# Selective scan: the input term of 20 of 32 items on TensorE, its diagonals built by ScalarE

### Which function is being tuned?

```python
def _selective_scan(x, delta, Bm, Cm, A):
    h0 = jnp.zeros((x.shape[0], A.shape[0], A.shape[1]), x.dtype)

    def step(h, inp):
        xt, dt, bt, ct = inp
        A_bar = jnp.exp(dt[..., None] * A)
        h = A_bar * h + (dt * xt)[..., None] * bt[:, None, :]
        y = jnp.einsum('ben,bn->be', h, ct)
        return (h, y)
    ...
A = -jnp.exp(A_log)
delta = jax.nn.softplus(x @ wd1.T @ wd2.T + wd2_b)
Bm = x @ wb.T
Cm = x @ wc.T
y = _selective_scan(x, delta, Bm, Cm, A)
y = y + x * W_D
```

### What does the change do?

The states whose input term TensorE makes are 1, 2, 4, 5, 7, 8, 10, 11, 13 and 14 in place of 2, 5, 8, 11 and 14. The diagonal matrices, before one GpSimd selection over 128 x 1024 for each such state, become eight ScalarE copies of the identity for each state, scaled by a column of B. GpSimd keeps the products of 12 items. VectorE's and TensorE's code is unchanged.

```diff
-    by_tensor = [n % 3 == 2 for n in range(N)]
+    by_tensor = [n % 3 != 0 for n in range(N)]
...
         def _(pool):
...
-            def diagonal(m):
-                if m == 0:
-                    pool.wait_ge(s.b_read, 1)
-                if m >= 2:
-
-                    pool.wait_ge(s.turned_bu, NT * (m - 1))
-                pool.affine_select(out=diag[:, m % 2], in_=b_tok[:, :, diagonals[m]:diagonals[m] + 1].to_broadcast([128, CHUNKS, 128]),
-                                   compare_op=ALU.is_equal, fill=0.0, base=0, pattern=[[0, CHUNKS], [-1, 128]],
-                                   channel_multiplier=1).then_inc(s.diag_ready, 1)
-
             for k in range(ITEMS):
                 n, t = divmod(k, NT)
-                if k == NT:
-                    diagonal(0)
                 if by_tensor[n]:
-                    if t == 0 and diagonals.index(n) + 1 < len(diagonals):
-                        diagonal(diagonals.index(n) + 1)
                     continue
...
         def _(act):
...
+            def diagonal(m):
+
+                if m >= 2:
+                    act.wait_ge(s.turned_bu, NT * (m - 1))
+                for c in range(CHUNKS):
+                    a = nc.scalar.activation(diag[:, m % 2, c, :], ident[:], ACT.Copy,
+                                             scale=b_tok[:, c, diagonals[m]:diagonals[m] + 1])
+                a.then_inc(s.diag_ready, 1)
+
             decays(0)
             decays(1)
...
+            act.wait_ge(s.consts, 2)
+            act.wait_ge(s.b_read, 1)
+            diagonal(0)
             for k in range(2, ITEMS):
                 decays(k)
+                n, t = divmod(k, NT)
+                if by_tensor[n] and t == 0 and diagonals.index(n) + 1 < len(diagonals):
+                    diagonal(diagonals.index(n) + 1)
```

### What does the profiler show before the change?

How to read it: one execution, slowest core, us unless ns; L and a number is a source line. 1 busy time by engine, 2 the same in 40 slices (tenths; PEclk the granted TensorE clock), 3 DMA queues, 4 the chain that set the end, 5 groups by cost and what they waited for, 6 DMA issues and landing times. The chain is left out here.

```text
span 2515.0 us, 29403 instructions; the slowest of 8 cores (2454.8 to 2515.0 us)
## 1 busy us (share of the span) xinstructions
PE 2041.7 (81%) x10285; PEld 1014.4 (40%) x10285; DVE 1682.9 (67%) x2338; ACT 1255.4 (50%) x1716; POOL 511.3 (20%) x536
## 2 busy tenths in 40 slices
PE   2677999888779998887777787876999858889757
PEld 1453233256433333553333444352333433436425
DVE  5754878379367782974995656565886548838566
ACT  2884556666335566655223443343667424555404
POOL 2000022055000001641641302030000120113303
PEclk6787789999778898998778989988999889989988
DMA  1002300010020000221220202024000140003152
GB/s 26 1 1 88 98 14 14 1 43 26 1 76 4 20 4 1 51 46 44 84 101 1 68 21 77 1 69 77 14 14 1 41 142 24 18 1 111 47 121 72
DMA packets 104885, 104.54 MB, mean 42 GB/s; under 512 B 52884, under 2 KB 73364, under 8 KB 104228
## 3 DMA queue, kind: packets, MB, share of 16 engines
q1 hardware_dynamic: 104740, 102.68, 14.8%
HBM read 88.17 MB, written 14.02 MB: 41 GB/s over the span
## 5 line engine op out<-in xcount | busy, mean ns | idle before, releaser
L1504 DVE TENSOR_REDUCE a_halves<-a_ring 128x1 f32<-128x512 f32 (+3 forms) x848 | 523.3, 660 | 104.9 <-PE a_ring L1323 83.7
L1483 ACT ACTIVATE a_prob<-a_s_ps 128x1024 f32<-128x1024 f32 x480 | 455.3, 982 | 274.4 <-PE a_s_ps L1359 270.6
L1323 PE MATMUL a_ring<-stacks_k,stacks_q 128*128 128x512 bf16 (+3 forms) x901 | 323.3, 397 | 23.5 <-DVE a_running L1500 12.3
L653 POOL TENSOR_TENSOR m_held_low<-m_held,m_held_high 128x512 fp32r<-128x512 f32 x169 | 262.9, 1565 | 295.9 <-ACT m_held_high L624 295.1
L790 DVE TENSOR_TENSOR m_held<-m_held,m_wide 128x512 f32<-128x512 f32 x240 | 276.4, 1187 | 35.0 <-DMA m_wide<-m_in_dram 34.8
L1359 PE MATMUL a_s_ps<-stacks_q,stacks_k 128*128 128x512 bf16 x960 | 287.5, 385 | 10.1 <-ACT a_prob L1483 9.6
L1375 PE MATMUL a_o_ps<-a_prob,v 128*9 128x512 f32 (+1 forms) x1920 | 250.3, 603 | 2.0 <-ACT a_prob L1483 1.1
L624 ACT ACTIVATE m_held_high<-m_held 128x512 fp32r<-128x512 f32 (+1 forms) x251 | 157.5, 630 | 146.9 <-DVE m_held L790 87.7
L1323 PEld LDWEIGHTS a_ring<-stacks_k,stacks_q 128*128 128x128 bf16 x901 | 91.4, 101 | 271.5 <-DVE a_halves L1504 150.9
L541 PE MATMUL m_out_ps<-m_held_high,L_wd_high 128*128 128x512 f32 x240 | 104.2, 434 | 57.7 <-DVE m_held_low L805 56.8
L1359 PEld LDWEIGHTS a_s_ps<-stacks_q,stacks_k 128*128 128x128 bf16 x960 | 87.5, 102 | 132.2 <-issue 55.9
(11 more groups left out here) (588 smaller groups left out, 3560.8 us busy)
## 6 DMA issues: line engine op xcount, KB each, us to landing
m_wide<-m_in_dram SPq DMA_DIRECT2D x160, 128.0 KB, 3.0
m_wide<-m_in_dram SPq DMA_DIRECT2D x64, 256.0 KB, 3.6
s_cb<-scan_rows SPq DMA_DIRECT2D x11, 1024.0 KB, 5.2
heads<-i_part SPq DMA_DIRECT2D x12, 384.0 KB, 3.3
heads<-i_part SPq DMA_DIRECT2D x36, 128.0 KB, 3.2
l_vs<-l_v_rows SPq DMA_DIRECT2D x16, 256.0 KB
l_gs<-l_g_rows SPq DMA_DIRECT2D x16, 256.0 KB, 7.9
stacks_q<-heads SPq DMA_DIRECT2D x26, 128.0 KB, 2.8
```

The lines of the kernel that those rows point to most:

```text
L653: nc.gpsimd.tensor_tensor(held_low[0:part, u % HELD, :], held[0:part, u % HELD, :], held_high[0:part, u % (EARLY + 1), :].bitcast(F32), AL ...
L1323: mm = nc.tensor.matmul(bank(use + i)[:, 0:keys], qs[:, g, pair, q * 128:(q + 1) * 128], ks[:, g, r, pair, kh * TB:kh * TB + keys], start= ...
L1483: nc.scalar.activation(prob[:, step % 4, 2 * pair:2 * pair + 2, off:TB], s_ps[:, use % 2, :, off:TB], ACT.Exp, scale=SCALE).then_inc(s.s_r ...
L1504: V.reduce_max(halves[:, q // 4, 2 * (j % 2 * 4 + q % 4) + j // 2, kh:kh + 1], ring[:, use % 3, 0:keys], AX.X).then_inc(s.ring_read, 1)
```

### How long did it take before?

| | before |
|---|---|
| median of 3 runs | 2488.66 us (2486.14 to 2551.35) |
| span of the profiled execution, slowest core | 2515.0 us |
| spans of the 8 cores in it | 2454.8 to 2515.0 us |
| busy over the span: PE / DVE / ACT / POOL | 81% / 67% / 50% / 20% |
| first scan starts, last output multiply starts | 1188.0 us, 1333.6 us |

### What happened to the run time?

The edit cost 1.2% of the run time.

The changed kernel is slower by 1.2%: the ratio to the kernel before is 1.0122, 95% interval 1.0100 to 1.0143, which is +30 us (25 to 36) on 2489 us and counts as the same at 2%. The median over all six executions is 2541.36 us (2511.70 to 2620.53); three of the six ran with one die at a lower clock, the other three took 2511.70, 2519.49 and 2523.55 us, and the ratio is taken from such undisturbed runs alone.

A forecast was written before the change was run, and what follows sets the result against it. The prediction took VectorE to set the order inside the scan: 2488.7 us less 28 us of GpSimd contention plus 58 us of new waits for TensorE gives 2518 us, 1.2% slower, range 2498 to 2541 us.

The forecast's parts named there:

- VectorE sets the order of the stage: Inside the scan, VectorE's one scan and one multiply per item set the order; the other engines only feed it.
- Turned items that stand side by side make VectorE wait for a sum and a product, 12 times: TensorE's product follows item m-2's output sum, now often item k-2's, which awaits VectorE's multiply just ahead: 12 waits.
- 4.8 us a wait, 58 us: VectorE's 12 new waits, estimated at 4.8 us each with the clock mixed, add 58 us.
- 28 us of contention go, 6 us stay: Of 34 us excess on VectorE, about 6 us stay, as GpSimd then mostly runs beside PSUM scans; 28 us go.
- GpSimd's work is what stretches VectorE's instructions: Slower scans from GpSimd's buffer and slower output multiplies were read as GpSimd working beside VectorE: 34 us of excess.
- ScalarE's diagonals are off the path: ScalarE's eight small diagonal copies per state have room in its idle time; no time was added for them.

### Why was the prediction right, and where a reason of it was not?

Three terms are used below. A turned item is one of the 32 items of work (a state for 128 channels) whose input term TensorE makes; it makes it by a product, its matmuls with the diagonal matrices; and an output sum is TensorE's matmul with the identity, which adds up what VectorE has multiplied.

The prediction was 2518 us, 1.2% slower, as -28 us of contention between GpSimd and VectorE and +58 us of new waits. The measured ratio of 1.0122 (1.0100 to 1.0143) puts the kernel at 2519 us. The mechanism was the one forecast; that the two figures lie within 1 us of each other is partly luck, since the waits came out 5 us larger than forecast and the whole kernel grew by 30 us (25 to 36) where the stage on the profiled core grew by 33.6 us. The main cause of the outcome is the order of TensorE's work: VectorE stands still 12 times for a product that is issued behind an output sum, 63.0 us in all. With the products issued ahead of the sums, and nothing else altered, the waits came to 1.9 us and the kernel to 0.9893 (0.9866 to 0.9920) of the time before, 2464 us: the change's idea gains some 27 us once it is not paid for with these waits.

- *VectorE sets the order of the stage.* It held: the stage grew by 33.6 us, and this is VectorE's 63.0 us of waits less its 27.8 us of shorter instructions, less 1.5 us of small gaps.
- *Turned items that stand side by side make VectorE wait for a sum and a product, 12 times.* It held on every core, 12 waits each. It is the distance between an item and the item behind whose sum its product is issued that counts: with 16 turned items in groups of two, only two waits (13.0 us) were left and the ratio was 0.9966.
- *4.8 us a wait, 58 us.* The term was a little small: 5.25 us each, 63.0 us. Four waits lasted 3.9 us, at the full granted clock, and eight 5.57 to 6.88 us, with part or nearly all of the sum and the product at the lower level of 1.2 GHz. Twelve waits of 3.92 us would have made 47 us, so some 16 us of the 63.0 are, as an estimate, the lower clock. TensorE idled between the waits while VectorE scanned and multiplied, and its granted clock over the stage was 0.78; with the same matmuls and the products first it was 0.96.
- *28 us of contention go, 6 us stay.* The size was met: 27.8 us went and, against undisturbed lengths of 2.287 and 1.20 us, (2.460 - 2.287) x 12 + (1.329 - 1.20) x 32 = 6.2 us stayed. The reason that was given, that GpSimd then mostly runs beside scans from PSUM, held only in part: by the timeline, of the 28.9 us of GpSimd's products some 10 us ran beside such scans and some 9 us fell into VectorE's new waits, where they cost nothing. With the waits gone 10.9 us of contention stayed in place of 6.2, since each pair of GpSimd products after the first now stretched a multiply to between 2.6 and 3.3 us. So the two terms of the sum were not independent: 4.7 us of the gain went again when the waits went.
- *GpSimd's work is what stretches VectorE's instructions.* It held: with GpSimd's products from the third on cut to 8 of 1024 columns in the kernel before, VectorE's busy time fell by 27.7 us and the time to 0.9869 (0.9847 to 0.9892) of what it was.
- *ScalarE's diagonals are off the path.* It held: with 20 items on TensorE and the diagonals left on GpSimd, the kernel had the same ratio of 1.0122 (1.0093 to 1.0151) and the same 12 waits (61.9 us).

The scans with one input in PSUM took 2.285 to 2.289 us in every kernel, with GpSimd beside them or not, while the multiply, both of whose inputs lie in SBUF, went from 1.20 to 3.01 us where a pair of GpSimd products ran. The Trainium skill, page "SBUF — State Buffer", section "Who interferes with whom", states this as a rule: a VectorE instruction with two inputs in SBUF shuts out, and is shut out by, a GpSimd instruction that reads SBUF, and one with a single SBUF input, outside VectorE's two-port modes, isn't touched. The trace agrees: the multiply of 3.01 us began 0.44 us behind the first GpSimd product, and what it was longer by, 1.81 us, is close to what was left of that product (2.34 us undisturbed).

### What carries over to other kernels?

When work moves to an engine with an order of its own, look at what stands ahead of it in that engine's queue: a product that is ready to run but sits behind a sum waiting for the consumer turns a buffer of two into a buffer of none. A look-ahead counted in a list of special items ("two places on in the list") shrinks when the list gets denser; count it in the consumer's steps. And price a contention that is taken away together with the waits that come in: idle time hides contention, and once the waits are mended part of it comes back (4.7 us here).

### What did the runs show of the hardware?

TensorE's granted clock over the stage was 0.78 before and 0.78 after, although the changed kernel gave it 160 more matmuls; with the products first, and the same matmuls in 125 us in place of 180, it was 0.96. In the changed kernel TensorE stood idle for 3.55 to 5.50 us, while VectorE scanned and multiplied (and for 11.45 us ahead of the first), before each chain of sum and product that ran in part or nearly whole at the lower level of 1.2 GHz; before the four chains that VectorE waited for and that ran at the full clock of 2.4 GHz it was idle for 0.5 to 0.7 us. Not every slow chain began slow: one, behind 3.55 us of idle time, ran its first 1.0 us at a granted clock of 1.00 and the next 1.5 us at 0.55. With the products first no idle time ahead of a sum that VectorE ended was over 2.2 us, though one sum behind 2.07 us still ran at 0.61. So the waits cost twice in this kernel, by their length and by the clock at which the sum and the product in eight of them ran.

GpSimd's selection over 128 x 1024, by which the kernel before builds its diagonals, took 1.09 us where VectorE scanned from PSUM, 1.4 to 1.6 us where it began during one of VectorE's multiplies, and 3.1 us where it began during a scan with both inputs in SBUF. Where it began 0.1 us ahead of such a scan, it kept its 1.09 us and the scan took 3.12 us in place of 2.29. So the 3.08 us that it takes on average in the profile before are mostly waiting, and not its price.
